# Shifting a pair of score tiles with four 32-row matmuls ahead of the scores

### Which function is being tuned?

```python
scores = jnp.einsum('bhsr,bhlr->bhsl', q_r, k_r)      # 16 heads, 256 queries, 1601 keys, r = 64
attn = jax.nn.softmax(scores, axis=-1)
ctx_c = jnp.einsum('bhsl,bld->bhsd', attn, kv_rope)
```

### What was edited?

The shift now uses one row in each group of 32 rows of SH in place of one in each of 64: a second reduction writes the same maxima to rows 0 and 32, beside rows 64 and 96. Four matmuls of 32 rows each, one for each bank of the pair, open the accumulation of all four banks, ahead of the pair's first unit; the two matmuls of 64 rows that closed each tile are gone. Opening all four banks takes the exponentials of both tiles of the pair before.

```diff
-                cols = nmW[:, :, :].rearrange("p b (j r) -> p j b r", r=DC)
-                dve.tensor_reduce(cols[:, :, :, 0], pmax[:, :, :, :], AX.X, ALU.max, negate=True).then_inc(nm_done, 1)
+                cols = nmW[:, :, :].rearrange("p b (j r) -> p j b r", r=HP)
+                dve.tensor_reduce(cols[:, 2:4, :, 0], pmax[:, :, :, :], AX.X, ALU.max, negate=True)
+                dve.tensor_reduce(cols[:, 0:2, :, 0], pmax[:, :, :, :], AX.X, ALU.max, negate=True).then_inc(nm_done, 1)
...
+            def shifts(p):
+
+                if p:
+                    pe.wait_ge(p_ready, 2 * p)
+                for j in range(4):
+                    t, rows = 2 * p + j // 2, slice(j * HP, (j + 1) * HP)
+                    g, k = divmod(t, NK)
+                    if k == j % 2 == 0 or (k == 1 and j == 0):
+                        freed(pe, "nm", g)
+                    if p == 0:
+                        released(pe, AT_LOOP[SC[j]])
+                    m = tile_rows(t)
+                    pe.matmul(psum[0:m, SC[j], :], ones_r[rows, 0:m], SH[g % 2][rows, :], start=True, stop=False, skip_group_check=True)
...
-                if t >= 2:
-                    pe.wait_ge(p_ready, t - 1)
...
-                    pe.matmul(o, K1[rows, k0:k0 + m], QU[g % 2][rows, :], start=True, stop=False, skip_group_check=True)
+                for rows, o in both:
+                    pe.matmul(o, K1[rows, k0:k0 + m], QU[g % 2][rows, :], start=False, stop=False, skip_group_check=True)
...
-                    pe.matmul(o, K2[rows, k0:k0 + m], QU[g % 2][rows, :], start=False, stop=False, skip_group_check=True)
-                if k == 0:
-                    freed(pe, "nm", g)
-                for rows, o in both:
-                    pe.matmul(o, ones_r[rows, 0:m], SH[g % 2][rows, :], start=False, stop=True, skip_group_check=True).then_inc(sc_full, 1)
+                    pe.matmul(o, K2[rows, k0:k0 + m], QU[g % 2][rows, :], start=False, stop=True, skip_group_check=True).then_inc(sc_full, 1)
...
             for p in range(NPAIR):
 
+                shifts(p)
                 for half in range(2):
```

More of the change, by code:

```diff
@@ L1204, in score_tile @@
                 m, k0 = tile_rows(t), k * P
-                if t >= 2:
-                    pe.wait_ge(p_ready, t - 1)
                 both = [(slice(s * DC, (s + 1) * DC), psum[0:m, SC[2 * (t % 2) + s], :]) for s in range(2)]
-                for s, (rows, o) in enumerate(both):
-                    if t < 2:
-                        released(pe, AT_LOOP[SC[2 * t + s]])
-                    pe.matmul(o, K1[rows, k0:k0 + m], QU[g % 2][rows, :], start=True, stop=False, skip_group_check=True)
+                for rows, o in both:
+                    pe.matmul(o, K1[rows, k0:k0 + m], QU[g % 2][rows, :], start=False, stop=False, skip_group_check=True)
                 if k == 0:
```

### What does the profiler show before the change?

One profiled execution on the slowest core, in us unless ns is written; L12 is line 12 of the kernel. 1 busy time (PEld: TensorE's weight loads), 2 busy tenths in 40 slices (PEclk: granted clock), 3 DMA queues, 4 the chain that ended last, 5 costly groups with the idle time before them and its releaser, 6 DMA issues.

```text
span 220.3 us, 3873 instructions; the slowest of 8 cores (217.7 to 220.3 us)
## 1 busy us (share of the span) xinstructions
PE 209.5 (95%) x1553; PEld 130.1 (59%) x1553; DVE 152.8 (69%) x260; ACT 91.7 (42%) x108; POOL 110.9 (50%) x88
## 2 busy tenths in 40 slices
PE   6899999999999999999899999999999999999883
PEld 6857767775675665467365465366546544446762
DVE  2254956789979966416977569887764699578673
ACT  2003037223347673446365474544540838430221
POOL 5309220000010099999799999029999973700300
PEclk9999999999999999999999999999999999999999
DMA  5999996000027000000005000000000000000000
GB/s 129 304 227 315 228 391 216 3 3 0 3 80 300 3 0 0 0 4 1 0 0 195 0 0 0 3 0 0 0 3 0 0 3 0 0 1 3 0 24 24
DMA packets 3649, 13.58 MB, mean 62 GB/s; under 512 B 432, under 2 KB 944, under 8 KB 2864
## 3 DMA queue, kind: packets, MB, share of 16 engines
q1 hardware_dynamic: 3632, 13.34, 20.1%
HBM read 13.07 MB, written 0.26 MB: 61 GB/s over the span
## 4 chain that ended last, share of the span: by engine, by line
PE 86%; DVE 9%; issue 2%; ACT 2%; POOL 0%; DVEq 0%; POOLq 0%
PE psum L1234 20%; PE psum L1192 9%; PE psum L1211 6%; PE psum L1219 5%; PE psum L1215 5%; PE psum L1223 5%; PE psum L1268 3%; PE psum L1179 3%; PE psum L1316 3%; PE psum L1337 3%; DVE pmax L746 2%; PE psum L1149 2%; PE psum L1128 2%; PE psum L1099 2%; DVE vs L781 2%
## 5 line engine op out<-in xcount | busy, mean ns | idle before, releaser
L473 POOL TENSOR_TENSOR fold_room<-fold_room 128x1024 f32<-128x1024 f32 (+1 forms) x33 | 78.6, 2381 | 31.3 <-DVE fold_room L770 28.5
L551 ACT ACTIVATE fold_room<-psum 128x1024 f32<-128x1024 f32 (+1 forms) x52 | 52.3, 1025 | 53.5 <-PE psum L1223 53.3
L1234 PE MATMUL psum<-fold_room,kv 128*64 128x512 f32 (+1 forms) x208 | 50.3, 604 | 0.0
L746 DVE TENSOR_REDUCE pmax<-psum 128x1 f32<-128x402 f32 x48 | 27.6, 575 | 17.7 <-PE psum L1192 14.0
L1192 PE MATMUL psum<-K,QU 64*128 64x402 f32 x128 | 30.1, 410 | 2.7 <-DVE pmax L746 1.2
L1192 PEld LDWEIGHTS psum<-K,QU 64*128 64x128 f32 x128 | 17.1, 183 | 20.4 <-issue 10.4
L747 DVE TENSOR_REDUCE pmax<-psum 128x1 f32<-128x402 f32 x48 | 27.1, 565 | 0.0
L1234 PEld LDWEIGHTS psum<-fold_room,kv 128*64 128x64 f32 (+1 forms) x208 | 12.8, 136 | 21.1 <-issue 18.3
L1211 PE MATMUL psum<-QU,K 64*128 64x512 f32 (+1 forms) x104 | 23.6, 414 | 0.0
L1219 PE MATMUL psum<-QU,K 64*128 64x512 f32 (+1 forms) x104 | 22.3, 391 | 0.0
L1223 PE MATMUL psum<-SH,ones_r 64*128 64x512 f32 (+1 forms) x104 | 22.2, 389 | 0.0
(11 more groups left out here) (166 smaller groups left out, 287.3 us busy)
## 6 DMA issues: line engine op xcount, KB each, us to landing
fold_room<-in_Wq SPq DMA_DIRECT2D x2, 1024.0 KB, 18.7
WoT<-in_Wo SPq DMA_DIRECT2D x1, 2048.0 KB, 26.2
fold_room<-in_kc_q SPq DMA_DIRECT2D x4, 384.0 KB, 14.2
WoT<-in_w_gate SPq DMA_DIRECT2D x1, 1024.0 KB, 6.5
WoT<-in_w_up SPq DMA_DIRECT2D x1, 1024.0 KB, 8.8
WoT<-in_w_down SPq DMA_DIRECT2D x1, 1024.0 KB, 5.4
fold_room<-in_W_qr SPq DMA_DIRECT2D x4, 192.0 KB, 11.8
kckv<-in_kc_kv SPq DMA_DIRECT2D x1, 512.0 KB, 21.3
```

The lines of the kernel that those rows point to most:

```text
L473: pool.tensor_tensor(acc[g % 2][0:m, :], acc[g % 2][0:m, :], probs[0:m, slot(t), :], ALU.add).then_inc(added[g], 1)
L551: act.activation(probs[0:m, slot(t), :].rearrange("p (s n) -> p s n", s=2), psum[0:m, 2 * (t % 2):2 * (t % 2) + 2, :], ACT.Exp).then_inc(p ...
L746: dve.tensor_reduce(pmax[:, 0, blk, k:k + 1], psum[:, b0, 0:CH], AX.X, ALU.max).then_inc(free[b0], 1)
L1234: ins = pe.matmul(psum[s * DC:(s + 1) * DC, PV, :], kv[0:m, k, 0:DC], probs[0:m, slot(t), s * QC:(s + 1) * QC], start=k == 0, stop=k == NK ...
```

### How long did it take before?

| | |
|---|---|
| time before, median of 3 | 222.03 us |
| profiled execution | 222.13 us, span 220.3 us |
| PE busy | 209.5 us, 95% |
| DVE busy | 152.8 us, 69% |
| ACT busy | 91.7 us, 42% |
| POOL busy | 110.9 us, 50% |
| chain that ended last | PE 86%, DVE 9%, issue 2%, ACT 2% |
| L1223, the shifts behind the scores | 104 matmuls, mean 389 ns |
| L1192, the units | 128 matmuls, mean 410 ns |
| granted TensorE clock, mean | 0.998 to 1.000 on all cores |

### What was expected?

The prediction took TensorE's order of work from first to last score tile as the bound; terms of +1.8, 0, -1.8, +0.7 and +0.2 us summed to +0.9 us, giving 222.9 us, range 220.3 to 225.2.

### Did it help?

The edit cost 2.5% of the run time.

The changed kernel takes 228.09 us (median) against 222.03 us. The ratio is 1.025, with a 95% interval of 1.017 to 1.032. So it is slower beyond doubt; whether by more or less than 2% these runs do not settle. The time lies above the range that was given.

What follows compares the result with a forecast made beforehand.

Steps and rivals of the forecast that it cites:

- What bounds the kernel: Whole kernel: TensorE's order of work from the first score tile to the last sets the time; last-ending chain 86% PE.
- The removed waves do not pay between units: Score tiles between maximum units: VectorE's loop of about 1.2 us holds, so a tile shorter by 0.23 us gains nothing.
- The added wave outside that loop: Ahead of the first unit in 13 pairs with three units: +0.2 us each, some 4 hiding it, +1.8 us.
- The nine pairs without units: The 9 pairs of score tiles without maximum units: each gains 0.2 us, -1.8 us together.
- The four pairs with two units: Pairs 0, 5, 7 and 12: they come out even, no change in time.
- Some four of the thirteen full pairs: Of 13 pairs with three units, some 4 wait on VectorE's additions anyway and hide the added wave, leaving +1.8 us.
- The wait for the copied shifts: Pair after the transposes of group 1: shifts now come first and wait for their 0.60 us copy, +0.7 us.
- The second reduction: Before the transposes: delays them at most 0.2 us in one or two groups, +0.2 us.
- The rival: All 26 pairs: wave of four takes about 0.43 us, skew stays, +5.2 us, 228.1 us; slower by over 2%: 0.10.

### Why was the prediction wrong?

- **What bounds the kernel: right.** The forecast took TensorE's order of work as the bound. The whole loss, 6.1 us, lies in the 26 pairs of score tiles and just ahead of them, and the chain that ended last is 89% TensorE.
- **The removed waves do not pay between units: right.** The forecast said that the loop from a unit through VectorE's maximum to the next unit is as long as a score tile and a unit, so that shorter tiles only make TensorE wait. From the first unit to the context products a full pair took 2.78 us before and 2.77 us after, with two waves less, and VectorE's first maxima stayed 1.18 us apart. With VectorE's maxima cut to half the columns in both kernels, the plain full pairs of the changed kernel fell by 0.41 us, those of the kernel before by 0.19 us. The totals of the two cut kernels still differed by 5.6 us, so that this pair of runs bears the loop out in those pairs only.
- **The added wave outside that loop costs 0.2 us: this is the term that failed.** A wave is a group of matmuls that run side by side, two of 64 rows or four of 32. The forecast counted the wave of four, ahead of a pair's first unit, at 0.23 us like any other wave. It takes 0.43 us. Over 26 pairs the 0.20 us make 5.2 us, about the distance from the forecast's 222.9 us to the measured 228.09. Not because the four matmuls share the engine: a second wave of four behind the first added only 0.23 us a pair. The missing 0.20 us is the switch from 32-row to 64-row matmuls. While all are of one row size, the next weights load while the wave before runs; the first load of the other size starts only after the running wave is nearly done. The weight loads of the changed kernel, in a pair without units:

```profile
186.44 0.19 PEld L1214 LDWEIGHTS psum<-SH,ones_r 32*128 32x128 f32 x4 [0.81 <-ACT fold_room L551]
186.89 0.19 PEld L1222 LDWEIGHTS psum<-QU,K 64*128 64x128 f32 x2 [0.25 <-issue]
187.00 0.19 PEld L1226 LDWEIGHTS psum<-QL,K 64*128 64x128 f32 x2
```

  The second load trails the first by 0.45 us, the third, of the same size as the second, by 0.11. Where the kernel before only had its shifts cut from 64 to 32 rows, in their old place, it took 12 us more (230.2 against 218.2 us from the first to the last instruction) for 52 passages in and out; one of them, between 64-row waves, measured 0.41 us. The Trainium skill, page "TensorEngine Tiling (Array Packing)", section "Key Properties", says that a change of tiling mode drains TensorE; these traces agree, as the load of the other size waits for the running wave.
- **The nine pairs without units gain 0.2 us each, 1.8 us in all: failed by the same term.** The saved wave (0.23) and the switch (0.20) cancel. They gained next to nothing (-0.12 to +0.01 us each), and one, pair 20, lost 0.41.
- **The four pairs with two units come out even: failed by the same term.** Pairs 0, 7 and 12 lost 0.20 to 0.31 us; pair 5 comes below.
- **Some four of the thirteen full pairs hide the wave behind VectorE's additions: right in the sum.** Nine full pairs paid 0.43 or 0.44 us each, and the other four, 1, 9, 10 and 14, changed by 0.0 together. They did not do so one by one: pairs 9 and 14 gained 0.59 and 0.43 us, pair 1 lost 0.19 and pair 10 0.82. Why these four was not followed up.
- **The wait for the copied shifts, +0.7 us: right in kind and size.** Where transposes and the next pair stand back to back, the loads of the group's first shifts waited 0.62 us for ScalarE's copy. The pair that this falls into, 5, grew by 0.94 us, which is 0.63 to 0.74 more than the other pairs with two units.
- **The second reduction, +0.2 us: it cost nothing.** It ends 0.09 us behind the first, and the transposes of groups 1 to 3 start 1.87 us after the first context product in both kernels.
- **Not forecast:** after the pair with only half the context products, the wave waits for the exponentials of both tiles, which costs 0.41 us; and ahead of the first pair the wave adds 0.34 us.
- **The rival had the price right, and not the mechanism.** The forecast named a slower end, at 228.1 us, in which the wave takes 0.43 us and a skew between row groups stays through the pair, and gave 0.10 to slower by over 2%. The price and the time came out. The skew did not: the steps behind the switch are back at 0.23 us within the pair. That the time was met is luck as far as the reason goes: each of the 26 pairs pays about 0.20 us once either way. The extra is a load that waits, and it falls only where the row size changes.

The main cause: the shifts were moved out of a stretch in which TensorE waited for VectorE anyway into one in which TensorE does not wait, and the wave that four side-by-side matmuls should save is used up by the change of row size, 0.43 us where 0.23 was counted. With the shifts moved ahead of the pair as plain 64-row matmuls a core took 224.1 us from its first to its last instruction, with the change 224.35, before 218.2: the place accounts for all of the loss, and the width gives nothing back. By the terms: nine full pairs at +0.43 or +0.44 make 3.9 us; pair 5 makes 0.9, the other pairs with two units 0.7, pair 20 0.4, and the start 0.3; the rest cancels to within 0.2 us.

### What carries over to other kernels?

Count TensorE's matmuls in waves of one row size and add a switch (here 0.20 us out of 32 rows, 0.41 us in and out) before packing four narrow ones into one wave: in a stream of 0.23 us waves a switch eats the wave that it saves. And look first for the loop that sets the distance between two pieces of work: what was taken out from inside it brought nothing here, and what was put outside was paid in full, so filler belongs where the engine already waits. Even there the row size counts: with the 32-row wave put behind the first unit, inside the loop, a plain full pair won back only 0.11 of its 0.43 us, as the wave was then entered from 64-row matmuls too.

### What did the runs show of the hardware?

- Four 32-row matmuls of 512 columns into four banks run side by side: 0.23 us for a further wave of four, as for a wave of two 64-row ones.
- Changing the row size between 64-row waves costs time in both directions: 0.10 us more into 32 rows, 0.20 more out of them, and 0.11 more at the step behind. The matmul records show it as 0.49 us against 0.39, the weight loads as 0.25 to 0.37 us without a load.
- A busy row of the timeline hides a wait: of the two matmuls of a unit the first starts on time, the second waits for its bank, and the rows of this unit and of the scores behind it grow to 0.67 us (from 0.45 and 0.39) while PE counts as busy throughout.
